# Token scores from three pieces of 128 rows in row tiles of 64, and another order of the first steps

### Which function is being tuned?

```
query = x @ Wq;  keyt = ctx[:, :124] @ Wk;  valt = ctx[:, :124] @ Wv
hs = softmax(query @ keyt.T / sqrt(40), by head) @ valt
ca = ctx[:, 124:]                            # 4 extra tokens of a sequence
ca_q1 = einsum('btc,th->bch', ca, Wq_ca)[:, indices]
ca_hs1 = mha(ca_q1, x, x)                    # "channel scores"
ca_hs2 = mha(ca_hs1 @ Wq, ca @ Wk_ca, ca @ Wv_ca)
out = (hs + ca_hs2) @ Wout + b_out + x
```

### Which lines change?

- Queries and keys are projected into three pieces of 128 columns, each two tiles of 64. Heads 0 to 5 fill the first 40 rows of a tile. Heads 6 and 7 are split: 24 of their rows lie in the last rows of the tiles of the first piece, 16 in those of the second. The 32 columns for m lie in the third piece, behind the heads' 40 rows.
- The masked copies of the keys are gone: there is one plain copy, and one with all but the last 24 rows of each tile set to zero. The mask of the second is one more column of the masks that are loaded.
- A sequence's scores are six products of 40 rows, from row 0 and row 64 in turn, and four of 64 rows for the split heads, two of which add to the other two. Even heads go to the first bank, odd ones to the second; values and output weights follow that order of heads.
- The extra values' projection goes first in the prologue, their first product with the output weights takes the place of the second run of warming products, and g comes behind the chain that makes m; loads of weights are reordered to suit, and a memset of padding columns is gone.

```diff
@@ -30,10 +30,12 @@
 XC = 3
 CP = 2
 
-QC = 2 * KC
-QW = HID + HT
-Q_CHUNKS = [slice(0, KC), slice(KC, QC), slice(QC, QW)]
-KL = QW - QC
+QW = NC * 128
+HALF = 64
+HEAD_ORDER = [0, 2, 4, 6, 1, 3, 5, 7]
+SPLIT_D = HALF - D
+M_AT = D
+M_N = HT // 2
 
 M_PART = [0, 0, 0, 1, 1, 2]
 CA_PART = [0, 1, 2, 0, 1, 0]
@@ -128,7 +130,7 @@
             + ["PV2", "PV3"])
 
 
-RING_A = Ring(["k2T", "G0", "CA0", "CA1", "QM", "MT", "G1", "QT01", "G2"],
+RING_A = Ring(["k2T", "CA0", "CA1", "QM", "MT", "G0", "QT01", "G1", "G2"],
               ["XGa", "V0a", "V1a"] + of_a(0, 1), of_a(1, 1), of_a(1, 0), ["P3T"])
 RING_D = Ring(["v2T", "VW0", "MsT", "KT2"],
               ["VW1", "KT01a", "PV0", "VW2", "VW3"] + of_d(0, 1)[1:], of_d(1, 1), of_d(1, 0),
@@ -344,12 +349,12 @@
                     .then_inc(out_free[b], 16)
 
             sp.dma_start(caT[:], ca_cols).then_inc(loaded_caT, 16)
+            sp.dma_start(wv_ca[:], Wv_ca).then_inc(loaded_wv_ca, 16)
             sp.dma_start(wk_ca[:], Wk_ca).then_inc(loaded_wca, 16)
-            sp.dma_start(wv_ca[:], Wv_ca).then_inc(loaded_wv_ca, 16)
             load_xT(0)
             sp.dma_start(wout_heads[:], Wout_heads).then_inc(loaded_wh, 16)
             load_ctx(0)
-            sp.dma_start(wk[:, :, 0:HID], Wk).then_inc(loaded_wk, 16)
+            sp.dma_start(wk[:], Wk).then_inc(loaded_wk, 16)
             sp.dma_start(wv[:], Wv).then_inc(loaded_wv, 16)
             load_xh(0)
             sp.wait_ge(x_split, X_SPLIT)
@@ -583,16 +587,17 @@
                 par = 0 if at == "prologue" else 1 - at.par
                 src = piece(at, name)
                 if name == "MT":
-                    ins = copy(m[:, :].rearrange("k (b n) -> k b n", b=2),
-                               src[:, 0:2 * KL].rearrange("k (b n) -> k b n", b=2)[:, :, HID - QC:KL])
+                    ins = copy(m[:, :].rearrange("k (b n) -> k b n", b=4),
+                               src[:, 0:2 * S].rearrange("k (b n) -> k b n", b=4)
+                                   [:, :, M_AT:M_AT + M_N])
                 elif name in ("XG", "XGa"):
                     ins = copy(xg[:, :, :, 0:HD], src[:, 0:2 * HEADS * HD]
                                .rearrange("k (b h n) -> k b h n", b=2, h=HEADS))
                 elif name == "QT01":
-                    ins = copy(qT[:, par, 0:2, :], src[0:KC, :].rearrange("p (c n) -> p c n", c=2),
+                    ins = copy(qT[:, par, 0:2, :], src[:, :].rearrange("p (c n) -> p c n", c=2),
                                SCALE)
                 elif name == "QM":
-                    ins = copy(qT[0:KL, par, 2, :], src[0:KL, 0:2 * S], SCALE)
+                    ins = copy(qT[:, par, 2, :], src[:, 0:2 * S], SCALE)
                 ins.then_inc(a_drained, 1)
 
             def values(src, par, b):
@@ -657,7 +662,6 @@
                      src.bitcast(BF16).rearrange("p (b q) -> p b q", b=8)).then_inc(a_drained, 1)
 
             setup("k2T")
-            setup("G0")
             act.wait_ge(loaded_xT, 16)
             copy(xT_r[0][:], xT[:]).then_inc(x_split, 1)
             act.wait_ge(loaded_wq, 16)
@@ -668,13 +672,13 @@
             front("prologue", "MT")
             act.wait_ge(loaded_ctx, 16)
             copy(ctxT_r[0][:], ctxT[:]).then_inc(ctx_split, 1)
-            act.wait_ge(zeroed, 1)
             act.wait_ge(loaded_wk, 16)
             high_weight(wk, wk_r, CP - 1)
             act.wait_ge(loaded_wv, 16)
             high_weight(wv, wv_r, CP - 1)
+            setup("G0")
+            front("prologue", "QT01")
             setup("G1")
-            front("prologue", "QT01")
             setup("G2")
 
             def first_part(at):
@@ -825,19 +829,11 @@
                 par = 0 if at == "prologue" else 1 - at.par
                 src = piece(at, name)
                 if name in ("KT01", "KT01a"):
-                    for j in range(3):
-                        for c in range(2):
-                            ins = v.tensor_scalar(
-                                k_blocks[:, c, j],
-                                src[0:KC, c * 2 * KEYS:(c + 1) * 2 * KEYS]
-                                    .rearrange("p (b k) -> p b k", b=2),
-                                hmask[:, 0, j, 0:1], None, ALU.mult)
+                    copy(k_rows[:].rearrange("p c b k -> p (c b k)"), src[:, 0:4 * KEYS])
+                    ins = v.tensor_scalar(k_rest[:].rearrange("p c b k -> p (c b k)"),
+                                          src[:, 0:4 * KEYS], rest_mask, None, ALU.mult)
                 elif name == "KT2":
-                    for j in range(2):
-                        ins = v.tensor_scalar(
-                            k_last[:, par, j],
-                            src[0:KL, 0:2 * KEYS].rearrange("p (b k) -> p b k", b=2),
-                            hmask[0:KL, 0, j, 0:1], None, ALU.mult)
+                    ins = copy(k_last[:, par].rearrange("p b k -> p (b k)"), src[:, 0:2 * KEYS])
                 else:
                     ins = copy(m_rows[:, :, :, :],
                                src[:, 0:2 * S].bitcast(BF16)
@@ -990,10 +986,10 @@
             extra_values()
             low_x()
             low_wq()
+            values_out(0)
             dve.wait_ge(a_drained, RING_A.no("prologue", "CA1")[0] + 1)
             pick_ca(0)
             stack_m()
-            values_out(0)
             front("prologue", "MsT")
             low_ctx()
             maxima(0, S)
@@ -1249,16 +1241,19 @@
             def token_scores(at, b):
 
                 tok = slice(b * S, (b + 1) * S)
-                for half, runs in enumerate((((0, 0, 3), (1, 0, 1)), ((1, 1, 2), (2, 0, 2)))):
-                    col = 0
-                    for c, j, heads in runs:
-                        width, rows = heads * KEYS, KL if c == 2 else KC
-                        keys = k_last[:, at.par] if c == 2 else k_blocks[:, c]
-                        last = mm(scores[half][:, col:col + width], qT[0:rows, at.par, c, tok],
-                                  keys[:, j:j + heads, b, :],
-                                  start=True, stop=True)
-                        col += width
-                    last.then_inc(scored, 1)
+                for c in range(NC):
+                    keys = k_last[:, at.par, b] if c == 2 else k_rows[:, c, b]
+                    for half in range(2):
+                        rows = slice(HALF * half, HALF * half + D)
+                        mm(scores[half][:, c * KEYS:(c + 1) * KEYS], qT[rows, at.par, c, tok],
+                           keys[rows], start=True, stop=True)
+                for c in range(2):
+                    for half in range(2):
+                        rows = slice(HALF * half, HALF * half + HALF)
+                        last = mm(scores[half][:, NC * KEYS:4 * KEYS], qT[rows, at.par, c, tok],
+                                  k_rest[rows, c, b], start=c == 0, stop=c == 1)
+                        if c == 1:
+                            last.then_inc(scored, 1)
 
             def turn_probs(n, keys):
                 for half in range(2):
@@ -1298,7 +1293,8 @@
                     if h % 4 == 0:
                         pe.wait_ge(turned_out, at.lin(4, 2 * b + (h // 4 + 1)))
                     last = mm(dst[:, h * D:(h + 1) * D], probsT[0:keys, h, :],
-                              v_sb[0:keys, at.par, b, h * D:(h + 1) * D], start=True, stop=True)
+                              v_sb[0:keys, at.par, b, HEAD_ORDER[h] * D:(HEAD_ORDER[h] + 1) * D],
+                              start=True, stop=True)
                     if k == 3 and h == 2 and at.kind != "last":
                         turn_stack(at.next(), 0)
                         turn_probs3(at.next())
@@ -1370,27 +1366,25 @@
 
             pe.wait_ge(cleared, 1)
             keep_warm(7)
+            extra_values()
             setup("k2T")
-            setup("G0")
-            extra_values()
             pe.wait_ge(made, 3)
             turn_ca(0)
             turn_ca(1)
-            keep_warm(7)
+            values_out(0)
             pe.wait_ge(wq_split, 3)
             front("prologue", "QM")
-            values_out(0, range(0, 1))
             front("prologue", "MT")
-            values_out(0, range(1, NC))
+            setup("G0")
             pe.wait_ge(made, 6)
             front("prologue", "MsT")
-            setup("G1")
             got_d("prologue", "MsT")
             channel_scores(0, FIRST, 0)
             front("prologue", "QT01")
             turn_stack(FIRST, 0)
             pe.wait_ge(w_parts, 2)
             front("prologue", "KT2")
+            setup("G1")
             setup("G2")
 
             def first_part(at):
@@ -1502,6 +1496,22 @@
         cols = a.reshape(PAIRS, 2 * S, a.shape[2]).transpose(0, 2, 1)
         return np.stack([layout(p).reshape(-1, layout(p).shape[1] * 2 * S) for p in cols])
 
+    def in_order(a):
+        return np.concatenate([a[h * D:(h + 1) * D] for h in HEAD_ORDER])
+
+    def by_rows(a, extra):
+        cols = np.zeros((a.shape[0], QW), a.dtype)
```

(64 more changed lines are left out.)

### What did one profiled run look like?

How to read it: one execution, slowest core, us unless ns; L and a number is a source line. 1 busy time by engine, 2 the same in 40 slices (tenths; PEclk the granted TensorE clock), 3 DMA queues, 4 the chain that set the end, 5 groups by cost and what they waited for, 6 DMA issues and landing times.

```text
span 235.8 us, 5788 instructions
## 1 busy us (share of the span) xinstructions
PE 219.3 (93%) x1816; PEld 190.2 (81%) x1816; DVE 167.8 (71%) x494; ACT 136.3 (58%) x458; POOL 56.6 (24%) x147
## 2 busy tenths in 40 slices
PE   6898899995999999999999999999999999999883
PEld 3766777895789987899689968997899789986782
DVE  2087885695585979497959785978688786977642
ACT  2466546463645683767475748375638654763850
POOL 5503208230601260035103330324030602100010
PEclk9999999999799999999999999999999999999999
DMA  6980360699005200530044002510152002000001
GB/s 176 284 252 16 129 149 28 154 198 252 18 28 182 79 3 29 149 112 1 0 137 148 0 0 80 166 39 0 56 167 63 0 28 83 0 3 28 28 3 56
DMA packets 11772, 19.60 MB, mean 83 GB/s; under 512 B 1437, under 2 KB 7933, under 8 KB 11757
## 3 DMA queue, kind: packets, MB, share of 16 engines
q1 hardware_dynamic: 11199, 18.27, 27.8%
q10 hardware_dynamic: 558, 1.14, 1.8%
HBM read 14.16 MB, written 2.62 MB: 71 GB/s over the span
## 4 chain that ended last, share of the span: by engine, by line
PE 77%; DVE 7%; SPq 4%; DMA 4%; ACT 3%; issue 2%; DVEq 0%; ACTq 0%
PE bank_a L1095 12%; PE scores L1257 11%; PE bank_d L1300 10%; PE bank_d L1354 7%; PE bank_d L1095 5%; PE turned L1090 5%; SPq L368 4%; PE bank_a L1187 4%; DVE neg_max L850 3%; PE turned L1245 3%; PE scores L1229 3%; PE scores L1090 3%; DMA xT<-in_x_cols 2%; PE bank_d L1143 2%; ACT probs L648 2%
## 5 line engine op out<-in xcount | busy, mean ns | idle before, releaser
L648 ACT ACTIVATE probs<-scores,neg_max 128x124 f32<-128x124 f32 x128 | 44.6, 376 | 7.6 <-DVE neg_max L850 7.6
L850 DVE TENSOR_REDUCE neg_max<-scores 128x4 f32<-128x512 f32 (+1 forms) x64 | 40.7, 675 | 4.0 <-PE scores L1257 2.4
L1300 PE MATMUL bank_d<-v_sb,probsT 124*128 124x40 f32 x256 | 31.0, 276 | 0.0
L1300 PEld LDWEIGHTS bank_d<-v_sb,probsT 124*128 124x128 f32 x256 | 30.7, 192 | 0.0
L637 ACT ACTIVATE probsT<-turned 128x512 f32<-128x512 f32 x32 | 17.4, 596 | 19.2 <-PE turned L1245 19.2
L648 ACT ACTIVATION_READ_ACCUMULATOR probs<-scores,neg_max 128x1 f32 x128 | 28.1, 220 | 0.0
L1095 PE MATMUL bank_a<-xT_r,wq_r 128*120 128x256 f32 (+1 forms) x192 | 26.7, 288 | 0.0
L1095 PEld LDWEIGHTS bank_a<-xT_r,wq_r 128*120 128x120 f32 (+1 forms) x192 | 23.5, 179 | 1.8 <-issue 1.4
L1354 PE MATMUL bank_d<-wout_r,hsT_r 128*128 128x320 f32 x128 | 23.2, 320 | 1.0 <-DVE hsT_r L948 1.0
L1257 PE MATMUL scores<-k_blocks,qT 120*128 120x372 f32 (+2 forms) x96 | 23.3, 379 | 0.0
L552 ACT ACTIVATE probsT<-turned 124x512 f32<-124x512 f32 x32 | 18.0, 620 | 7.5 <-PE turned L1090 7.4
(11 more groups left out here) (132 smaller groups left out, 421.7 us busy)
## 6 DMA issues: line engine op xcount, KB each, us to landing
xT<-in_x_cols SPq DMA_DIRECT2D x8, 384.0 KB, 4.1
x_h<-in_x_heads SPq DMA_DIRECT2D x8, 360.0 KB, 3.5
x_sb<-in_x SPq DMA_DIRECT2D x8, 320.0 KB, 3.8
vw_stack<-vw_part SPq DMA_DIRECT2D x16, 160.0 KB, 4.3
out<-out_sb SPq DMA_DIRECT2D x16, 160.0 KB, 1.8
ctxT<-in_ctx_cols SPq DMA_DIRECT2D x8, 256.0 KB, 4.0
wq<-in_Wq ACTq DMA_DIRECT2D x1, 528.0 KB, 10.0
wqT<-in_WqT ACTq DMA_DIRECT2D x1, 506.2 KB, 6.6
```

Source lines behind the costliest of these rows:

```text
L648: last = nc.scalar.activation(probs[:, h, 0:keys], scores[half][:, k * keys:(k + 1) * keys], ACT.Exp, bias=neg_max[:, h:h + 1], accum_out= ...
L850: v.tensor_reduce(neg_max[:, 4 * half:4 * half + 4], scores[half][:, 0:4 * keys].rearrange("q (h k) -> q h k", h=4), AX.X, ALU.max, negate ...
L1300: last = mm(dst[:, h * D:(h + 1) * D], probsT[0:keys, h, :], v_sb[0:keys, at.par, b, h * D:(h + 1) * D], start=True, stop=True)
```

### How fast was the old version?

| | |
|---|---|
| time, median of 3 runs | 239.2 us (238.67 to 239.5) |
| the profiled execution | 237.71 us, span of its records 235.8 us |
| PE busy | 219.3 us, 93% of the span |
| DVE, ACT, POOL busy | 167.8 (71%), 136.3 (58%), 56.6 (24%) us |
| granted TensorE clock, mean | 0.991 |
| chain that ended last, by engine | PE 77%, DVE 7%, DMA issue 4%, DMA 4%, ACT 3% |

### What was expected?

TensorE was taken to bound the steady part, busy for 23.5 of every 24 us. The sum was 239.2 - 7.5 - 2 - 1 = 228.7, put as 229 us, with 225 to 235 at 8 in 10.

### What happened to the run time?

New time over old: 1.0083, so slower.

| | before | after |
|---|---|---|
| time, median of 18 runs | 238.94 us (237.1 to 242.63) | 240.75 us (238.54 to 244.91) |
| the profiled execution | 237.71 us, span 235.8 us | 240.47 us, span 238.5 us |
| PE busy | 219.3 us | 217.1 us |
| DVE busy | 167.8 us | 155.9 us |
| granted TensorE clock, mean of the span | 0.991 | 0.946 |

The change made the kernel slower by 0.8%: the ratio is 1.0083, with a 95% interval of 1.0057 to 1.011. Ratios leave out slow executions, over 1.5% above the fastest of the same kernel, so that a ratio can differ from the quotient of the medians beside it.

The account below looks back on a forecast made before the run.

Parts of the forecast that it names:

- the row tiles: In the steady scores, ten paired products take 1.15 us, saving 0.55 us for each of 16 sequences; 7.5 us counted.
- the new order of the first steps: In the prologue, the extra values' first projection replaces idle warming products and queries' weights come earlier: 2 us saved.
- the keys' copies: In the first pair, six masked copies of keys, 2.40 us, become two wide ones of about 0.65 us: 1 us saved.
- The rival named in the forecast: In the scores, row tiles don't overlap: 1240 columns take 2.11 us, 6.7 us more in all, 243 us; slower 0.11.

Follow-up runs that it names:

- the mended order: The kernel after with two loads ahead, first value product back behind the turn of m, ten warming products, second part of g earlier: 229.5 us (0.9562).

### Why was the prediction wrong?

The forecast was 229 us, from 225 to 235; the kernel took 240.75 us for 238.94, a ratio of 1.0083. Three savings were added up, 7.5 us from the row tiles, 2 us from the new order of the first steps and 1 us from the keys' copies: the first was far too large, the second had the wrong sign, the third came in part. And a loss was missing.

**The main cause: the row tiles saved 0.23 us a pair where about 0.94 us was counted, and a load that came late cost more than that.** By the two traces the kernel after is 0.7 us late at its first scores and 3.6 us later still at the second pair's; from there to the end, seven of eight pairs, it wins back 1.6 us (167.2 us for 168.75).

**The row tiles: mechanism right, size wrong; the largest part of the miss.** The forecast put a call of the scores (one sequence's) at 1.15 us where it had been 1.69 to 1.76, 8.8 us for 16 calls, of which it counted 7.5. Tiles do run in pairs: made twice in a row, the second ten products took 1.12 us, and tile by tile, so that neighbours share a tile, a call took 2.15 us. But the first ten take 1.31 us, and the product behind them 0.2 us more than before. Those 0.4 us a call are the price of changing into row tiles and back, which the forecast left out. There was a hint of it: on either side of the column tiles of the kernel before, the weight loads show idle times of 0.19 and 0.20 us put down to "issue". A further 0.24 us a pair, 1.9 us in eight, went to a new wait for the exponentials, for which the forecast had taken off 1.3 us. What was left in the loop is 0.23 us a pair (24.68 to 24.45 us), 1.8 us in eight pairs. In the last unit of the last pair both banks' scores are done together after 1.36 us, where the first bank's had been done after 0.86 us, and that part of the chain got longer.

**What was missing: a load that lands late.** Both kernels wait at 56 us for the third pair's columns of x, issued behind sixteen copies; the wait grew from 3.1 to 5.0 us, and the clock, which falls around its end, stayed low for 10.2 us and not 3.4. Two of the load's sixteen parts landed 0.8 and 1.8 us behind the rest. With the load behind the copies, five traced versions had a 16 KB packet of instructions among the copies, and all five had the late load (7.3 to 7.7 us); two had no such packet, the kernel before and the one with the new order alone, and their load took 5.9 us. The kernel before, given 21 small products more and nothing else, got such a packet and the late load (7.3 us for 5.9, a wait of 4.5 us). Moving the tiles in memory changed nothing (7.5 us). So it was not the new scores' work that took their gain, but the late load that came with them: with the row tiles alone the time stayed at 239.05 us, a ratio of 0.9988, but with the load issued ahead of the copies the ratio to the kernel before was 0.9712 with the row tiles (231.13 us) and 0.9787 with the old scores (233.61 us). That their longer program, by way of the packet, makes the load late is the likely reason and not shown: that the packet holds TensorE's instructions is an inference from the pace at which such packets come, and that it holds up the two late parts is one too, as the trace names neither its engine nor theirs.

**The value product that was moved to the front of the prologue: a loss for a saving.** The forecast took 2 us off for the new order: less warming, and the weights of the queries earlier. It read how long the new product takes (about 1 us), not when its operand is there. The output weights land at 13.14 us, and TensorE, which took its products in the order of the program, stood 2.66 us idle ahead of that one; the clock was at 1.2 GHz, and the product took 3.57 us, where 1.62 us is its time at 2.4 GHz. The queries from which m is made had their weights at 14.24 us and were begun at 16.76 us; m came at 19.30 us, for 19.05 us before. With the new order alone, the old scores kept, the first scores began 0.8 us later than before (37.79 for 36.99 us); its time, 240.12 us, a ratio of 1.0034 (0.9994 to 1.0074), isn't told apart from the kernel before. With that one product back in its old place and warming products in the gap, m came at 16.70 us and the first scores began 3.2 us earlier (34.44 for 37.68 us). The ratio to the kernel before was then 0.9923 (0.9872 to 0.9975), from two executions of six; the median of all six was 240.5 us. With the load out of the way the times of the new order and the old can't be told apart (ratios of 0.9701 and 0.9712). The wait and the low clock weren't priced apart.

**The masked copies of keys: right in kind, smaller in size.** 2.40 us of VectorE's time became 0.67 and 0.73 us, and with the row tiles alone the first scores of the kernel begin 1.0 us earlier (35.98 for 36.99 us), for the 1 us forecast. But 0.4 us of that was won ahead of the copies (the keys' last projection before them begins at 30.44 for 30.84 us), so that about 0.6 us is theirs.

The rival named in the forecast, tiles that don't overlap, is not what happened; slower came by another way.

### What carries over to other kernels?

When a product is moved ahead in an in-order queue, look up when its last operand lands before counting its length: here one product ahead of its weights turned a counted saving of 2 us into first scores that began 0.8 us late. Count what it costs to enter and leave a tiling of the array, 0.4 us here for ten products of 1.12 us, and put more products between the two changes if the work allows it. The largest gain of the study wasn't in the change at all: the load that everything waits for, issued ahead of sixteen copies that nothing waits for yet, brought the kernel before from 239 to 233.6 us, and the kernel after, with the mended order, to 229.5 us.

### What did the runs show of the hardware?

- Row tiles of 64 with neighbours in turns: 1240 columns of float32 in 1.12 us, 0.9 ns a column, and 1.31 us with the entering; tile by tile 2.15 us, 1.7 ns a column. To enter took 0.2 us and to leave 0.2 us.
- A 16 KB packet of instructions took 1.40 us among the copies, and two of the sixteen parts of a load then landed 0.8 and 1.8 us behind the rest. With 21 products more ahead of it, such a packet came at 56.64 us where it had come at 59.53 us: a change in one stage can go with a later load in another.
- What a wait of TensorE costs is more than its length: two traced versions that stood idle 3.0 and 3.1 us at this place had 3.4 us at 1.2 GHz, from 1.8 or 1.9 us behind the wait's end, and five that stood idle 4.5 to 5.2 us had 6.8 or 10.2 us, from 1.7 to 2.4 us ahead of its end.
- The profile's clock says nothing ahead of its first record. The kernel before shows 1.00 from the start, but seven warming products that began at 14.38 us, ahead of that record at 16.65 us, took 2.70 us for 1.6 at full clock.
